# The first of eight groups in another order: where input weights load, who evicts, and when the sine table is transposed

## What was changed

The input weights `w_in` are loaded by SyncE's queue, between the tokens and the transposed tokens of group 0, instead of by ScalarE's queue. In group 0 ScalarE evicts three of the four tiles (`ACT_FIRST = 3`) instead of two, and VectorE the last one, after ScalarE is through. VectorE takes the raw statistics of group 1 ahead of that eviction instead of behind it. TensorE computes only half of the spectrum of group 1 before the transposed cosine table; the inputs of group 0 are then transposed, the second half of that spectrum follows, and the transposed sine table comes last. The filling matmuls behind the first spectrum go from 4 to 6, those at the end of the first pass from 8 to 4.

```diff
--- before.py
+++ after.py
@@ -265,8 +265,9 @@
         RATE_STEPS, TABLE_STEPS = 3, 9
         FIRST = 3
         WARM = 10
-        BRIDGE = 8
-        GAPS = 2, 4
+        BRIDGE = 4
+        GAPS = 2, 6
+        ACT_FIRST = 3
         WIDE_N = 48
         EARLY = 3
         ACT_ROWS = 3, 3
@@ -294,6 +295,8 @@
                         sp.wait_ge(small_in, 16)
                         sp.wait_ge(in_w_in, 16)
                     sp.dma_start(x_sb[:, g, :], x[g]).then_inc(x_in[g], 16)
+                    if g == 0:
+                        sp.dma_start(w_in[:, :], in_w).then_inc(in_w_in, 16)
                     sp.dma_start(xT_sb[:, g, :], xT[g]).then_inc(xT_in[g], 16)
                     if g == 2:
                         sp.dma_start(out_w_sb[:, :], out_w).then_inc(out_w_in, 16)
@@ -332,15 +335,13 @@
                         m = pe.transpose(dec_p[:, c * P:(c + 1) * P], scaled[:, g % 2, c, 2 * F:], ident[:, :])
                     m.then_inc(dec_mm, 1)
 
-                def tables_transposed():
-
-                    pe.wait_ge(cosines_done, 1)
-                    pe.wait_ge(sines_done, 1)
+                def table_transposed(o, single, made):
+
+                    pe.wait_ge(made, 1)
                     for c in range(TILES):
                         t = slice(c * P, (c + 1) * P)
                         for f in (slice(0, F), slice(F, P)):
-                            pe.matmul(out_p[f, t], cosines[:, c, :], ident[:, :], start=True, stop=True)
-                            m = pe.matmul(sine_p[f, t], sines[:, c, :], ident[:, :], start=True, stop=True)
+                            m = pe.matmul(o[f, t], single[:, c, :], ident[:, :], start=True, stop=True)
                     m.then_inc(table_mm, 1)
 
                 def inputs_transposed(g):
@@ -411,13 +412,14 @@
                         scan_out(s - 1)
                     if s < LAST:
                         decays_transposed(s)
-                        spectrum(s + 1, 0, TILES if s == 0 else 1)
+                        spectrum(s + 1, 0, HALF if s == 0 else 1)
                     if s == 0:
-                        tables_transposed()
+                        table_transposed(out_p, cosines, cosines_done)
                     inputs_transposed(s)
-                    if 0 < s < LAST:
-                        spectrum(s + 1, 1, TILES)
+                    if s < LAST:
+                        spectrum(s + 1, HALF if s == 0 else 1, TILES)
                     if s == 0:
+                        table_transposed(sine_p, sines, sines_done)
 
                         for n in range(BRIDGE):
                             pe.matmul(gram_p[:, 0:P], ident[:, :], ident[:, :], start=True, stop=True)
@@ -628,7 +630,7 @@
                     after(act, rotated, g - 1)
                     after(act, pin_done, g - 1)
                     after(act, dec_mm, g - 1)
-                    for c in range(HALF if g == 0 else TILES):
+                    for c in range(ACT_FIRST if g == 0 else TILES):
                         if c % HALF == 0:
                             act.wait_ge(spec_mm, 2 * g + c // HALF + 1)
                         ins = act.activation(scaled[:, g % 2, c, :], spec_p[c], ACT.Copy, scale=rs[:, g, c:c + 1])
@@ -659,7 +661,6 @@
 
 
                 act.dma_start(small[:, :], small_w).then_inc(small_in, 16)
-                act.dma_start(w_in[:, :], in_w).then_inc(in_w_in, 16)
                 act.wait_ge(pool_consts, 1)
                 act.activation(warm[:, 0:1], eps_row[:, 0:1], ACT.Sin)
                 act.wait_ge(centre_mm, 1)
@@ -1029,12 +1030,14 @@
                 first_variances(0)
                 coarse_phases()
                 fine_phases()
+                counted1 = statistics1(1)
                 dve.wait_ge(rooted, 1)
                 dve.wait_ge(spec_mm, 2)
-                for c in range(HALF, TILES):
+                dve.wait_ge(scaled_act, 1)
+                for c in range(ACT_FIRST, TILES):
                     ins = dve.tensor_scalar(scaled[:, 0, c, :], spec_p[c], rs[:, 0, c:c + 1], None, ALU.mult)
                 ins.then_inc(scaled_dve, 1)
-                first_variances(1)
+                first_variances(1, counted1)
                 counted1 = counted2 = None
 
                 def aggregated(k):
@@ -1082,7 +1085,7 @@
 
                     dve.wait_ge(scanned, g + 1)
                     if g == 0:
-                        dve.wait_ge(table_mm, 1)
+                        dve.wait_ge(table_mm, 2)
                     after(dve, out_mm, g - 1)
                     dve.tensor_tensor(gsin[:, g % 2, :], state[:, g % 2, :], sine_p, ALU.mult).then_inc(gsin_done, 1)
                     if g == 0:
```

## The computation

```python
# attention part
xn = layernorm(x)
decay = sigmoid(xn @ W_decay + b_decay)
rot = cos(freqs * 0.1) + 1j * sin(freqs * 0.1)
u = spectral[..., :nf] + 1j * spectral[..., nf:]      # spectral = xn @ W_spec
h[t] = (decay[t] * rot) * h[t-1] + u[t]               # a scan over 512 steps
x = x + concat([h.real, h.imag]) @ W_out
# expert part (product keys, top 8 of 32 x 32, gelu, softmax, weighted sum)
q = batchnorm(layernorm(x) @ w_q)                     # statistics over all 4096 tokens
x = x + experts(...)
```

## The kernel as it stood

| | |
|---|---|
| time, median of 3 | 136.86 us |
| the profiled execution's own time | 136.25 us |
| its span (slowest core; all 133.4 to 134.4) | 134.4 us |
| VectorE busy | 114.1 us (85%) |
| TensorE matmul busy | 107.2 us (80%) |
| ScalarE busy | 77.2 us (57%) |
| GpSimd busy | 69.4 us (52%) |
| granted TensorE clock, mean of the slowest core | 0.933 |

### Its profile

The page is one execution under the profiler, slowest core; times in us unless marked ns, Lnnn a source line. Parts: engine busy times, 40 slices in busy tenths (PEclk is TensorE's granted clock), DMA queues, the critical chain, the costliest instruction groups (busy, mean ns, idle before and its releaser), DMA issues.

```text
span 134.4 us, 3264 instructions; the slowest of 8 cores (133.4 to 134.4 us)
## 1 busy us (share of the span) xinstructions
PE 107.2 (80%) x1074; PEld 90.0 (67%) x1074; DVE 114.1 (85%) x644; ACT 77.2 (57%) x175; POOL 69.4 (52%) x119
## 2 busy tenths in 40 slices
PE   5999987979999999999999999052002997679991
PEld 5997984968988989778889443040002995656990
DVE  1759899999998979893694899999999999999940
ACT  4049516386887759579154352918992023999601
POOL 4316486999989998686092595393006231100000
PEclk9999999999999999999999999975555799999998
DMA  4489999970000000000000000000000000000011
GB/s 124 141 238 312 304 304 298 360 268 7 2 0 2 0 0 7 0 0 0 0 0 5 2 0 0 0 2 0 2 0 0 7 5 0 5 0 0 5 39 39
DMA packets 3472, 8.34 MB, mean 62 GB/s; under 512 B 512, under 2 KB 1024, under 8 KB 3072
## 3 DMA queue, kind: packets, MB, share of 16 engines
q1 hardware_dynamic: 3168, 8.01, 19.0%
q10 hardware_dynamic: 288, 0.13, 0.4%
HBM read 7.88 MB, written 0.26 MB: 61 GB/s over the span
## 4 chain that ended last, share of the span: by engine, by line
PE 42%; DVE 38%; ACT 12%; POOL 3%; issue 2%; DVEq 0%; POOLq 0%; ACTq 0%
DVE bidx L1182 8%; PE pair_bank L319 7%; PE low_bank L382 5%; DVE eprod L1216 4%; PE out_bank L369 4%; DVE best L1175 4%; DVE posu L1197 4%; PE low_bank L393 3%; DVE X L1247 3%; ACT distance L773 3%; PE out_bank L370 3%; ACT X L778 3%; PE out_bank L580 3%; DVE state L1080 3%; DVE st L999 3%
## 5 line engine op out<-in xcount | busy, mean ns | idle before, releaser
L557 PE MATMUL pair_bank<-Yw,X 128*128 128x48 f16 (+2 forms) x256 | 7.9, 190 | 11.7 <-DVE X L1247 11.7
L833 POOL TENSOR_TENSOR rs<-ve,half_pow 128x4 f32<-128x4 f32 (+2 forms) x12 | 14.5, 1208 | 3.9 <-DVE ve L1017 2.0
L319 PE MATMUL pair_bank<-wc,xT_sb 128*128 128x256 f32 x64 | 16.2, 381 | 0.0
L557 PEld LDWEIGHTS pair_bank<-Yw,X 128*128 128x128 f16 x256 | 7.6, 101 | 12.1 <-DVE X L1247 12.0
L634 ACT ACTIVATE scaled<-pair_bank,rs 128x256 f32<-128x256 f32 x30 | 12.1, 472 | 5.9 <-PE pair_bank L319 5.1
L369 PE MATMUL out_bank<-out_w_sb,gcos 128*128 128x128 f32 x60 | 12.2, 285 | 2.3 <-POOL gcos L884 2.3
L999 DVE BATCH_NORM_STATS2 st<-x_sb 128x6 f32<-128x128 f32 x60 | 13.5, 279 | 0.2
L644 ACT ACTIVATE xn<-x_sb,sh,rs 128x128 f32<-128x128 f32 x30 | 12.3, 485 | 2.3 <-POOL sh L837 2.3
L884 POOL TENSOR_TENSOR gcos<-state,table 128x256 f32<-128x256 f32 x16 | 11.4, 729 | 3.2 <-DVE state L1080 2.4
L369 PEld LDWEIGHTS out_bank<-out_w_sb,gcos 128*128 128x128 f32 x60 | 9.1, 191 | 4.4 <-POOL gcos L884 3.6
L319 PEld LDWEIGHTS pair_bank<-wc,xT_sb 128*128 128x128 f32 x64 | 11.1, 190 | 1.0
(11 more groups left out here) (229 smaller groups left out, 297.2 us busy)
## 6 DMA issues: line engine op xcount, KB each, us to landing
x_sb<-x SPq DMA_DIRECT2D x8, 256.0 KB, 6.3
xT_sb<-xT SPq DMA_DIRECT2D x8, 256.0 KB, 6.8
key_sb<-key_w SPq DMA_DIRECT2D x1, 1296.0 KB, 12.1
wq_sb<-query_w SPq DMA_DIRECT2D x1, 1024.0 KB, 14.4
expert_sb<-expert_w SPq DMA_DIRECT2D x1, 1024.0 KB, 16.7
out_dram<-bias SPq DMA_DIRECT2D x2, 128.0 KB, 2.0
out_w_sb<-out_w SPq DMA_DIRECT2D x1, 128.0 KB, 5.4
w_in<-in_w ACTq DMA_DIRECT2D x1, 96.0 KB, 3.5
```

Of the source, the lines that this page charges most:

```text
L319: m = pe.matmul(spec_p[c], xT_sb[:, g, c * P:(c + 1) * P], wc[:, :], start=True, stop=True)
L557: ins = pe.matmul(o[:, 0:w], hot(m, b * TB + t), Yt[:, first:first + w], start=(h == 0), stop=(h == 1))
L833: ins = pool.tensor_tensor(rs[:, k, c], ve[:, k, c], half_pow[:, c], ALU.pow)
```

## On the chip

Change in run time: -0.92%.

The kernel after takes 135.63 us (median of 4 runs, 135.61 to 135.67) against 136.86 us for the kernel before (4 runs by then, 136.6 to 137.04). The ratio is 0.9908 with a 95% interval of 0.9889 to 0.9928, so between 1.0 and 1.5 us are gone. Timed anew beside more runs of before, it was 135.50 against 136.64 us, ratio 0.9919 (0.9898 to 0.9940). Every ratio leaves out the four executions of these sets that took 143.3 to 144.5 us, in which cores of one die show a lower granted clock (down to 0.784).

The account below looks back on a forecast made before the run. The prediction took the first pass of the pipeline as the bound, with TensorE's tables ahead of pin's transposes; the scan gains about 1.15 us, gsin 1.0 us, and later groups shift along, giving 135.8 us, range 135.2 to 136.7 us.

Parts of the forecast that it names:

- pin earlier by 0.65 us: Group 0, rotated input of the scan: claimed to end at 13.0 instead of 13.65 us.
- GpSimd's part: Group 0, GpSimd's work for pin: claimed to end at about 12.2 us, after tables ready at about 11.2 us.
- table work: Group 0, ScalarE, evicting one tile more: claimed to start at about 10.1 instead of 9.55 us.
- scan earlier by 1.15 us: Group 0, first scan, at 15.64 us before: claimed to start at 14.5 us, behind VectorE's statistics of group 2.
- The decays: Group 0, input to the scan, ready at 13.46 us before: claimed to come at about 14.0 us and no longer than that.
- gsin earlier by 1.0 us, since it waits for the sine table: Group 0, product waiting for the sine table at about 15.9 us: claimed to gain 1.0 us.
- no load is near its limit: Later groups, a full pipeline behind group 0: claimed to shift with it, as loads leave room; no size given.
- the sum: Whole kernel: claimed time of 135.8 us, with a range of 135.2 to 136.7 us.
- the place of the weights brings nothing: Input weights' load in SyncE's queue: claimed no gain by itself, as TensorE's warming matmuls last until about 5.95 us.
- The rival: First pass held back by group 1 tokens after 9.5 us or added fillers: 1.5 us, 137.3 us; slower chance 0.07.

## Looking back

### Why the prediction was right

**The cause.** In what follows each step is counted from the start of ScalarE's copy of the centred weights, which takes the uneven start of the cores out. pin is the rotated input of the scan, and gsin is the product with the sine table right behind it. The main cause of the gain is the new order on TensorE: the sine table and half of the second spectrum no longer stand ahead of the transposes of pin. With the move of work between ScalarE and VectorE undone (two tiles evicted by each, the statistics behind the eviction) the kernel still gained (135.85 against 136.56 us, ratio 0.9940), and the step to gsin fell from 9.73 to 9.21 us. With the order undone instead, nothing was gained (136.70 against 136.56 us, 9.83 us to gsin). Both together give 8.81 us. So the second part is worth 0.40 us, but only once the first is in: while TensorE is late, a sooner pin is waited away (VectorE idled 1.23 us before the scan in that kernel). Once the sine table and half a spectrum are out of the way, TensorE waits for pin (0.47 us in the kernel with that move undone), and a pin that is 0.55 us sooner lets its transposes start 0.40 us sooner, and the sine table behind them too. By themselves the two parts give 0.52 and -0.10 us; together they give 0.92 us. Which half of the new order, the sine table or the half spectrum, gives how much, no run tells. The bridging matmuls, four instead of eight, went with the order, but they stand behind gsin and cannot shorten the step to it.

**Forecast: pin earlier by 0.65 us.** Measured 5.79 to 5.25 us: 0.54 us. The statistics moved ahead of the eviction do fill time in which VectorE idled. A tenth was lost because pin waits 0.24 us for GpSimd's part, which ends 5.17 us behind the copy (11.09 + 0.73 - 6.65) where 5.04 us were forecast (12.2 - 7.16). Before, it ended at 4.70 us. The forecast moved it by 0.34 us only, although it moved the table work that it waits for by 0.55 us; that table work came 0.47 us later (2.39 to 2.86 us), and GpSimd's part with it by 0.47 us. This term was sized too small, by 0.1 us.

**Forecast: scan earlier by 1.15 us.** Measured 8.48 to 7.25 us: 1.23 us. The scan follows VectorE's statistics of group 2 directly, as forecast. The decays did not hold it up: they were ready 6.76 us behind the copy (12.74 + 0.67 - 6.65), close to the 6.84 us forecast (14.0 - 7.16).

**Forecast: gsin earlier by 1.0 us, since it waits for the sine table.** Measured 9.73 to 8.81 us: 0.92 us, and VectorE idles 0.3 us for TensorE ahead of it. This is the term that counts, and later groups keep it: 0.92 us are still there at the end of the attention stage. The forecast held that no load is near its limit. That was not quite so: one core of the kernel after waited 0.20 us for its transposed tokens and kept only 0.7 us of the gain to gsin. It was not the slowest core, and the gain stood.

**Forecast: the sum, 136.86 to 135.8 us, or 1.06 us.** Measured 1.23 us at first, 1.05 us with the weights' queue put back (136.56 to 135.51 us), 1.14 us timed anew. The path shows 0.92 us on every trace, and all intervals but the first (which begins at 1.0 us) hold that. The 0.1 to 0.3 us on top stay open, so it is in part luck that the sum came so close to the times: the slowest of eight cores sets the time, cores scatter by about 1 us in their spans, and the medians of before lay between 136.56 and 136.86 us in three sets of runs.

**Forecast: the place of the weights brings nothing.** By itself it gave 0.15 us, hardly to be told from nothing (ratio 0.9989, 0.9978 to 0.9999), and taking it out of the new kernel cost nothing that shows (ratio to before 0.9921 without it, 0.9919 with it). The reason given was too simple, though. It said that warming matmuls last until 5.95 us on the core looked at, and took that core for all: on another core of the same trace they ended at 5.45 us and TensorE then waited 0.71 us for the weights. That core was ahead of the slowest and lost only its lead. In the new kernel with the weights back in ScalarE's queue such a wait, about 0.2 us, did fall on the slowest core of the profiled execution, but that kernel's median was no longer for it (135.51 us). Whether the weights arrive in time differs from core to core and is not settled by the end of the warming matmuls on one core.

**The rival: late tokens of group 1, or the fillers, cost 1.5 us.** Late tokens did occur, though in neither trace of the kernel after itself: with the weights back in ScalarE's queue VectorE stood still for them on three cores (until 9.48 us on one), and with TensorE's old order on two. They cost 0.18 us on one core of the first kernel and 0.24 us on one of the second, about a sixth of what was set against them at most, and nothing on the other three, since only what exceeds the idle time before the eviction counts. The fillers cost nothing: with four of them behind the first spectrum in place of six, gsin kept its 8.81 us.

### What to carry to other kernels

An engine that runs in program order delays a step by whatever stands ahead of it, even if nobody waits for that: look in the timeline for a step whose data ended long before it started (here pin ended at 13.65 us and its transposes began at 15.02 us), and put work that is needed later behind it. Two changes at a place where engines wait for each other need not have separate values: the one that serves the later side has to come first, and the other, worth nothing or less by itself (-0.10 us here), may then count (0.40 us here). When cores start unevenly, compare traces by the distance from a common step, not by absolute times.

### What the runs showed of the hardware

The cores of one execution do not start TensorE at the same pace. The same ten warming matmuls, of two records each, took 3.95 us on core 5 of the kernel before and 4.64 us on core 7. A table by windows of these two cores (us, length, then busy time and number of instructions by engine, granted clock, DMA share, GB/s), 4.5 to 5.5 us, first core 5, then core 7:

```profile
4.50:5.50 1.00, 1.00 (x10) 1.00 (x10) 0.95 (x5) 0.00 (x0) 0.73 (x1) 1.00 0.00 0
```

```profile
4.50:5.50 1.00, 1.00 (x6) 1.00 (x6) 0.93 (x6) 0.00 (x0) 0.72 (x1) 1.00 0.00 0
```

Core 5 gets through ten matmul records and core 7 through six, with TensorE busy throughout and the granted clock written as 1.00 for both. Until then the two had the same count in every window. On core 7 a record takes 0.23 us in the warming (4.64 us for 20) and 0.13 us for the like fillers behind the first spectrum (1.05 us for 8). So the pace tells what the granted clock in these rows does not: core 5 goes over to its upper level (2.4 GHz) in this window while core 7 is still at the lower (1.2 GHz), and the copy of the centred weights starts at 6.01 us on the one and at 7.16 us on the other. The page "TensorE: Matmul & The Clock Gate" of the Trainium skill, section "What's actually happening", says that the engine begins at 1.2 GHz and that the point of the change varies from run to run; the trace agrees, and here it varies among the cores of one execution. Some core is nearly always late: a copy at 7.16 or 7.17 us is found in the kernel before, in after, and in four of the other six profiled executions. In the kernel before that core is the slowest (134.4 us); in the kernel after it is not (133.7 us, against 133.8 us on core 5, whose copy began at 6.65 us), so the start is one part of what makes a core the slowest.

In the kernel after, the table load between cosines and sigmoid began 0.02 us behind the cosines and took 1.28 us, and the next activation began 0.01 us behind it (load at 11.34 us, activation at 12.63 us). The page "ScalarE: Activation LUTs" of the Trainium skill, section "What ACT_TABLE_LOAD costs", has about 1283 ns for the load, with which the trace agrees, and about 1380 ns for a drain besides; no such time stands on either side of the load here, so in this kernel the switch costs 1.3 us by its trace.
